# The second attention's TensorE order: two steps as one iteration, with the value products between the scores

### What does this kernel compute?

```python
x = L0_attn_x                                   # (2, 512, 256)
xn = _layernorm(x, axis=-1)
x = x + _L0_attn_ref(xn, ...) + _L0_ffn_ref(xn, ...)
xn = _layernorm(x, axis=-1)
x = x + _L1_attn_ref(xn, ...) + _L1_ffn_ref(xn, ...)

def _L1_attn_ref(hidden_states, Wq, Wk, Wv, Wo, gate):   # 16 heads of 16
    ...   # q, k, v = hidden_states @ W.T, rotary embedding on q and k, split into heads
    k_feat = jax.nn.elu(k) + 1.0
    memory = jnp.einsum('bhsd,bhse->bhde', k_feat, v)
    ...   # mem_out = (q_feat @ memory) / (q_feat @ norm_term)
    scores = jnp.einsum('bhqd,bhkd->bhqk', q, k) * scale
    attn = jnp.einsum('bhqk,bhkd->bhqd', jax.nn.softmax(scores, axis=-1), v)
    g = jax.nn.sigmoid(gate)
    combined = g * mem_out + (1.0 - g) * attn
    combined = combined.transpose(0, 2, 1, 3).reshape(B, S, H)
    return combined @ Wo.T
```

### What does the change do?

TensorE's loop goes over two steps at a time. For two steps the order was: turned scores, two scores, values, turned scores, two scores. Now it is: turned scores, two scores, values, one score, turned scores, one score. The turning of the maxima comes at the end of the iteration, as does that of the results; of the router products, two sets follow each other. Four scores now run in sequence where there are no turned scores and values yet. The table that assigns banks (turns) follows the new order. TensorE waits for the copy of the router's logits one step earlier, and VectorE makes that copy one step earlier; VectorE's copy of the turned results comes one step later.

```diff
--- before.py
+++ after.py
@@ -1163,7 +1163,7 @@
 
 
         LAG_MAX, LAG_T = 9, 13
-        SLOTS = TILES + LAG_T + 4
+        SLOTS = TILES + LAG_T + 5
         turned_bank = (psum[:, 3:5, :], psum[:, 5:7, :])
         z1_bank = bank[7]
 
@@ -1191,11 +1191,11 @@
         def turns():
 
             order = []
-            for n in range(SLOTS):
+            for n in range(0, SLOTS, 2):
                 if n < TILES:
-                    order += [("score", 2 * n), ("score", 2 * n + 1)]
-                if max_quad(n) is not None:
-                    order.append(("max", max_quad(n)))
+                    order += [("score", y) for y in range(2 * n, 2 * n + 4)]
+                if max_quad(n + 1) is not None:
+                    order.append(("max", max_quad(n + 1)))
                 if z_quad(n, Z_TURN) is not None:
                     order.append(("z", z_quad(n, Z_TURN)))
             return order
@@ -1272,16 +1272,16 @@
                                           pairs[rows, g % PAIR_RING, 0, :], start=True, stop=True)
                 mm.then_inc(s_turned1, 1)
 
-            def score(x):
-
+            def score(y):
+
+                x, j = y // 2, y % 2
                 g, i = x // QT, x % QT
-                if i == 0:
+                if i == 0 and j == 0:
                     pe.wait_ge(s_pairs[g % PAIR_RING], 96 * (g // PAIR_RING + 1))
-                for j in range(2):
-                    rows = slice(64 * j, 64 * j + 3 * DH1)
-                    turn_free(pe, "score", 2 * x + j)
-                    nc.tensor.matmul(turn_bank("score", 2 * x + j)[:, :], pairs[rows, g % PAIR_RING, 0, i * P:(i + 1) * P],
-                                     pairs[rows, g % PAIR_RING, 1, :], start=True, stop=True).then_inc(s_score1, 1)
+                rows = slice(64 * j, 64 * j + 3 * DH1)
+                turn_free(pe, "score", y)
+                nc.tensor.matmul(turn_bank("score", y)[:, :], pairs[rows, g % PAIR_RING, 0, i * P:(i + 1) * P],
+                                 pairs[rows, g % PAIR_RING, 1, :], start=True, stop=True).then_inc(s_score1, 1)
 
             def turn_max(q):
                 pe.wait_ge(s_max1, 4 * QT * (q + 1))
@@ -1313,29 +1313,38 @@
 
             pe.wait_ge(s_k_rows, 2)
             pe.wait_ge(s_values, NT)
-            for n in range(SLOTS):
-                if n == LAG_T:
+            for n in range(0, SLOTS, 2):
+                t = n - LAG_T
+                if n == LAG_T - 1:
                     pe.wait_ge(s_mem, STEPS)
                     pe.wait_ge(s_k_rows, 4)
                     pe.wait_ge(s_lg, 1)
-                if LAG_T <= n < TILES + LAG_T:
-                    turned(n - LAG_T)
+                if 0 <= t < TILES:
+                    turned(t)
                 if n < TILES:
-                    score(n)
-                if max_quad(n) is not None:
-                    turn_max(max_quad(n))
+                    score(2 * n)
+                    score(2 * n + 1)
+                if product_tiles(n) is not None:
+                    value_products(product_tiles(n))
+                if n < TILES:
+                    score(2 * n + 2)
+                if 0 <= t + 1 < TILES:
+                    turned(t + 1)
+                if n < TILES:
+                    score(2 * n + 3)
+                if max_quad(n + 1) is not None:
+                    turn_max(max_quad(n + 1))
                 if z_quad(n, Z_TURN) is not None:
                     turn_z(z_quad(n, Z_TURN))
-                if product_tiles(n) is not None:
-                    value_products(product_tiles(n))
                 if n == 0:
                     pe.wait_ge(s_rope, 2 * CHUNKS)
                     pe.wait_ge(s_mem, KC)
                     l1_turn_keys(pe, 1)
-                if n == 3:
+                if n == 2:
                     l1_memory(pe, 1)
                 if 4 <= n < 4 + NT:
                     mix1_logits(pe, n - 4)
+                    mix1_logits(pe, n - 3)
 
         def l1_attend_scalar(act):
             for n in range(SLOTS):
@@ -1385,11 +1394,11 @@
                     dve.wait_ge(s_kT, 4)
                     mix_gates(dve)
                     mix1_fill(dve)
-                if n == NT + 4:
+                if n == NT + 3:
                     mix1_logits_out(dve)
                 if n == TILES - 1:
                     mix1_choose(dve)
-                q = z_quad(n, Z_TURN)
+                q = z_quad(n - 1, Z_TURN)
                 if q is not None:
                     dve.wait_ge(s_zT1, q + 1)
                     nc.vector.tensor_scalar(L1a["attended"][:, q // 2, :, 4 * (q % 2):4 * (q % 2) + 4, :],
```

### What does the profiler show before the change?

One profiled execution on the slowest core, in us unless ns is written; L12 is line 12 of the kernel. 1 busy time (PEld: TensorE's weight loads), 2 busy tenths in 40 slices (PEclk: granted clock), 3 DMA queues, 4 the chain that ended last, 5 costly groups with the idle time before them and its releaser, 6 DMA issues.

```text
span 773.7 us, 12908 instructions
## 1 busy us (share of the span) xinstructions
PE 712.4 (92%) x3844; PEld 547.6 (71%) x3844; DVE 476.3 (62%) x1181; ACT 371.9 (48%) x770; POOL 319.6 (41%) x403
## 2 busy tenths in 40 slices
PE   3989999999999999998989996889989887999996
PEld 2778888888888888888776665765333326677775
DVE  5567576675767576674657755985687736333333
ACT  2566465564646565562445641722666681222221
POOL 5556572467326562441423260812000002366664
PEclk9999999999999999998999997975899998999999
DMA  6101010011003000000021100252243000011111
GB/s 215 42 14 40 17 55 1 15 31 54 14 1 117 2 0 0 0 1 0 1 94 44 52 21 1 36 98 56 42 69 57 2 21 1 14 41 41 41 41 61
DMA packets 20132, 28.09 MB, mean 36 GB/s; under 512 B 5440, under 2 KB 12352, under 8 KB 20048
## 3 DMA queue, kind: packets, MB, share of 16 engines
q1 hardware_dynamic: 20080, 27.50, 13.5%
HBM read 20.08 MB, written 1.05 MB: 27 GB/s over the span
## 4 chain that ended last, share of the span: by engine, by line
PE 67%; DVE 13%; issue 11%; ACT 6%; DMA 1%; POOL 1%; SPq 0%; ACTq 0%; POOLq 0%; DVEq 0%
PE bank L332 12%; PE bank L1607 7%; PE bank L1655 4%; PE bank L679 4%; PE bank L1283 3%; PE bank L1303 3%; PE bank L294 3%; DVE farena L1381 3%; PE bank L263 3%; DVE bank L406 2%; ACT rarena L384 2%; PE bank L280 2%; PE bank L1271 2%; PE bank L282 2%; PE bank L281 2%
## 5 line engine op out<-in xcount | busy, mean ns | idle before, releaser
L499 POOL TENSOR_TENSOR farena<-farena,small 128x128 f32<-128x128 f32 (+3 forms) x128 | 91.4, 720 | 173.1 <-DVE small L427 170.7
L361 ACT ACTIVATE farena<-bank,small 128x128 f32<-128x128 f32 (+3 forms) x128 | 67.7, 529 | 109.4 <-DVE small L406 108.6
L1381 DVE TENSOR_REDUCE farena<-bank 128x1 f32<-128x512 f32 x128 | 80.3, 684 | 26.8 <-PE bank L1283 26.8
L332 PE MATMUL bank<-xnT_hi,rarena 128*128 128x512 f32 x256 | 83.9, 410 | 1.5 <-DVE xnT_lo L125 1.4
L1354 ACT ACTIVATE farena<-bank 128x1024 f32<-128x1024 f32 x64 | 62.6, 1021 | 35.6 <-PE bank L1271 35.4
L354 ACT ACTIVATE rarena<-bank 128x512 fp32r<-128x512 f32 (+3 forms) x128 | 55.7, 435 | 41.5 <-PE bank L294 41.2
L413 DVE TENSOR_TENSOR rarena<-bank,rarena 128x512 fp32r<-128x512 f32 (+3 forms) x128 | 62.1, 486 | 4.7 <-ACT rarena L354 4.2
L406 DVE CUSTOM_DVE_ANT_0 bank<-bank,mask 128x128 f32<-128x128 f32 (+3 forms) x128 | 62.9, 491 | 2.8 <-PE bank L310 1.9
L438 DVE SCALAR_TENSOR_TENSOR rarena<-bank,small,rarena 128x512 fp32r<-128x512 f32 x64 | 47.6, 744 | 22.6 <-ACT rarena L384 22.6
L294 PE MATMUL bank<-ident,farena 128*128 128x128 f32 x320 | 56.6, 275 | 0.0
L1763 DVE TENSOR_TENSOR farena<-bank,farena 128x512 f32<-128x512 f32 x22 | 15.2, 691 | 64.2 <-PE bank L1607 64.2
(11 more groups left out here) (218 smaller groups left out, 1852.3 us busy)
## 6 DMA issues: line engine op xcount, KB each, us to landing
rarena<-rarena SPq DMA_DIRECT2D x96, 64.0 KB, 2.3
farena<-in_m_chunk SPq DMA_DIRECT2D x33, 128.0 KB, 2.0
farena<-in_w_qk SPq DMA_DIRECT2D x16, 256.0 KB, 2.6
farena<-in_m_expert SPq DMA_DIRECT2D x16, 192.0 KB, 2.4
farena<-in_w_v SPq DMA_DIRECT2D x4, 512.0 KB, 3.2
farena<-in_w_o SPq DMA_DIRECT2D x4, 512.0 KB, 3.2
X<-in_x SPq DMA_DIRECT2D x2, 512.0 KB, 4.4
out_x<-X SPq DMA_DIRECT2D x4, 256.0 KB, 2.5
```

Source lines behind the costliest of these rows:

```text
L332: mm = nc.tensor.matmul(out, lhs, rhs, start=(m == 0), stop=(m == len(terms) - 1))
L361: nc.scalar.activation(prob[:, uu % 4, tri(i):tri(i) + w], score_bank[i % 2][:, 0:w], ACT.Exp, bias=neg_max[:, i:i + 1], scale=-1.0, accum ...
L499: nc.gpsimd.tensor_tensor(p, p, row_inv[:, uu % 2, i:i + 1].broadcast_to((P, (i + 1) * P)), ALU.mult).then_inc(s_prob, 1)
L1381: nc.vector.tensor_reduce(L1b["row_max"][:, q % 2, i, 2 * (n // QT % 2) + j:2 * (n // QT % 2) + j + 1], turn_bank("score", 2 * n + j), X_AXIS,
```

### How long did it take before?

| what | value |
|---|---|
| median of 3 runs | 776.34 us (775.33 to 776.6) |
| the profiled execution, its own time | 775.5 us |
| span of its trace | 773.7 us |
| PE busy | 712.4 us (92%) |
| PEld busy | 547.6 us (71%) |
| DVE busy | 476.3 us (62%) |
| ACT busy | 371.9 us (48%) |
| POOL busy | 319.6 us (41%) |
| mean granted TensorE clock | 0.957 of full speed |

### Faster or slower?

The kernel now needs 0.94% less time.

| | before | after |
|---|---|---|
| median of 6 runs each | 776.11 us (775.27 to 776.63) | 768.81 us (766.84 to 771.10) |
| ratio after / before | | 0.9906, 95% interval 0.9885 to 0.9926 |
| the profiled execution, its own time | 775.5 us | 768.56 us |
| span of its trace | 773.7 us | 766.7 us |
| VectorE idle before the score reductions | 26.8 us | 18.8 us |

A forecast was written before the change was run, and what follows sets the result against it. The prediction took a loop through three score banks to set the pace in the second attention, with VectorE's reductions the limit after the change. 6 us saved less 2 lost gave 4 us saved: 772.3 us, range 768.0 to 776.8.

The forecast's parts named there:

- The bank wait under the values: Middle of the second attention: banks fill on both sides of the values, hiding the wait; 0.45 us saved per free cycle.
- VectorE's 2.48 us: Middle of the second attention: VectorE's time to reduce four scores, claimed to become the limit of a free cycle.
- The DMA of the maxima: Two cycles per eight tiles where turned scores need maxima by four DMAs: 6.45 us, expected to shrink by 0.2 us only.
- The early stretch: Before scores and turned scores run together: fourth of four grouped scores waits for a reduction; 0.5 us lost per iteration, four iterations.
- The 6: About 6 us saved over the roughly 45 steps where scores and turned scores run together, from 1.1 us for eight tiles.
- The 2: 2 us lost before that, where four scores are grouped ahead of two sets of router products.

### Why the prediction had the direction and the range right, and its reason for the gain wrong

The prediction was 772.3 us with a range from 768.0 to 776.8. The kernel went from 776.11 to 768.81 us: faster, inside the range, near its lower end, with a gain of 7.3 us where 4 were forecast. As the main reason given for the gain was wrong, hitting the range was in part luck.

In what follows a cycle is two steps of TensorE's loop: four scores, two turned pairs and the value products (the values) of two tiles. It is free when nothing is turned in it. Eight tiles are four cycles.

**The main cause.** One score now stands directly behind the value products, ahead of the turned pair. With that swap alone, in the kernel before, the time was 769.46 us beside 775.76, 6.3 us of the 7.3. With everything else of the change but not the swap it was 774.82 beside 775.39, no difference that the timing resolves. The mean granted clock had the same median, 0.958, with the swap alone and before. The swap works because the values lie in a closed loop. With three banks and four scores in a cycle, the score just ahead of the values waits for the reduction of the first score behind the previous values. The loop is read from the timeline of the changed kernel: values to next score 0.98 us (562.71 to 563.69), score to its reduction 0.54 (564.23), reduction 0.69, wake-up of TensorE 0.06, that score to the next values 0.42; together 2.69 us, which is the measured cycle. Before, the turned pair stood between the values and the next score and added 0.24 us: 2.93.

The Trainium skill, page "PSUM — Partial Sum Buffer", section "Engine vs sequencer instructions", says that matmuls start and complete in program order. The traces agree: the bank of the first score behind the values is free from about 0.12 us after they start (about 562.83, an estimate: the four reductions begin at 561.54, its own is the second, and two take 1.29 us), and it still starts 0.98 us after them.

**The bank wait under the values: wrong.** The prediction said that the banks are filled on both sides of the values, that the wait for a free bank falls under them, and that VectorE's 2.48 us becomes the limit, saving 0.45 us in a free cycle. It saved 0.24. There is still a wait for a bank just ahead of the values, 0.51 us at the weight load where it was 0.75, and VectorE still idles 0.20 us in each cycle. Placing the values among the scores was not what changed: before, too, they stood between two pairs of scores, with the turned pair behind them. Nor did four reductions drain under the values before, as the prediction read it: they began at 563.37, 1.17 us ahead of the values at 564.54, and the first was over by then. Two runs settle it. With both remaining scores directly behind the values and the turned pair after them, the time was 768.71 us, the same. With only half the columns of the values computed, eight tiles took 10.53 us instead of 11.80 and VectorE hardly idled; had the prediction been right, VectorE would have been the limit already and nothing could have been gained. (The total of that kernel, 771.77 us, does not show it, as its mean granted clock was 0.916 to 0.937 instead of 0.953 to 0.962.) The number 2.48 was also off as a limit: it is a burst of four ending in a gap, and sixteen reductions without a gap took 0.604 us each.

**The DMA of the maxima: wrong.** The prediction let the two cycles over that DMA shrink by 0.2 us only, held by the DMA, and the other two by 0.9. They did shrink by 0.02 us, from 6.45 to 6.43, but not because of the DMA: both turnings now lie in them, 1.04 us of TensorE's time, and no DMA is named as the last wait at their end. The other two shrank by 1.31 us, since one of them lost its turning. A sum for eight tiles of 1.1 us thus came near the measured 1.33 by two errors that offset each other, which is luck. The naming of a DMA in the trace before meant little: the turned pair started 0.98 us after the values, in order, in cycles with it and without it.

**What the 1.33 us for eight tiles are.** Four times 0.24 is 0.96; with the swap alone eight tiles took 12.16 us instead of 13.13, 0.97 less. The turning of the results cost 0.82 us between a score and the values (cycle 3.75 against 2.93) and costs 0.60 at the end of an iteration (3.29 against 2.69, with the two turnings apart): 0.22. Side by side they cost 1.04 instead of 1.20: 0.16. Together 1.34. The two lesser terms were not in the prediction. The split depends on the order of taking things back: undoing the swap in the changed kernel costs 0.80 us for eight tiles (12.60), not 0.96, since with it undone the two turnings side by side take 0.89 us instead of 1.04.

**The early stretch: right in kind, too small, and not seen in the result.** The prediction charged 0.5 us for each of four iterations, because with three banks the fourth of four scores waits for a reduction. At the reduced clock an iteration took 4.95 us instead of 4.19. With one set of router products put back behind each two scores, the first values began 3.0 us earlier, about 0.76 us for each of four iterations where 0.5 was charged, and the kernel took 767.02 us, 1.8 us less by the medians, though the intervals overlap. In the traces of before and after this is nearly invisible, first values at 539.03 and 539.20 us, for two reasons. One belongs to the change, and the prediction left it out: VectorE copies the router's logits one step earlier, and TensorE's wait for them fell from 1.71 to 0.47 us, 1.24 us gained; with the swap alone, where the copy stands as before, the wait was 1.71 us. The other is the clock. The kernel before ran its sixteen memory products at half the clock, 3.99 us instead of 2.12, and the changed kernel did not; before then had full clock from 517 to 520 us, where the changed kernel did not, and got some 0.8 us of the 1.87 back. Whether the change brings this different clock or the execution did, the runs don't settle. The swap alone also had the low clock from 510 to 516 us. Of five traced kernels whose program up to that point is the changed kernel's, four had full clock there, and one, with half the values, did not.

**The size.** The four groups of eight tiles between the values at 555.15 us before (553.61 after) and at 607.67 (600.82) give 5.3 us. By their start the changed kernel is 1.5 us ahead, and the cycles behind them give 0.3: together 7.15, by which its last values start earlier. The forecast sum was 6 less 2. The 6 were near. The 2 were 3.0, and were covered by the shorter wait for the logits, which belongs to the change, and by the clock of the traces compared. Taken from the runs instead, the swap gives 6.3 us, and the rest, the places of the turnings, the earlier copy of the logits and the grouping, about cancels (0.6 us, inside the noise).

### What carries over to other kernels?

Where a wait for a buffer seems to set the pace, follow it round until it closes on itself, and add up what stands in the loop in the engine's program order. Work that does not belong to the loop should not stand between its members: here, moving 0.24 us of matmuls behind one score brought nearly the whole gain, without a cheaper instruction or a further buffer. Before crediting an engine's busy time as the next limit, see whether the loop's length comes out above it, and before comparing one stretch of two traces, compare the granted clock of that stretch.

### What did the runs show of the hardware?

- The granted clock was 1.00 or 0.50 in the stretches that were read, apart from those in which it changed, and the places of the low stretches differed between executions of nearly the same program. From 510 to 516 us it was 0.50 before and 1.00 after; in the run with half the values it was 0.50 until 561 us instead of 547, and low again in two later stretches, and the total was 771.77 us although eight tiles took 1.27 us less. That kernel's mean granted clock was low in all of its ten executions (0.916 to 0.937, against 0.953 to 0.962), so this part comes with the kernel. The Trainium skill, page "TensorE: Matmul & The Clock Gate", Part 1, gives the same two levels, 1.2 and 2.4 GHz. For the rise of the clock behind the start of activity it gives a scatter of 500 ns from run to run; the 14 us by which the rise at 547 us came later with half the values are far more than that.
- A reduction of 128x512 took 0.604 us in a series of sixteen (9.66 us), and four with a gap behind them took 2.48 us.
- An idle time in front of an instruction can name an engine that did not hold the instruction up. The weight load behind the values stood idle 0.85 us and named VectorE in the kernel after, and a DMA or ScalarE in different cycles before, and in each of these the next matmul started 0.98 us after the values.
